# First stage of a decoder kernel: the keys' stacked rows by copies through scratch memory, the queries' alone by matmuls

## The chip, the cores and the metric

The kernel runs as one program on one core of a Trainium2 chip. Five engines matter: TensorE (PE in the profile; its weight loads are PEld), VectorE (DVE), ScalarE (ACT), GpSimd (POOL) and SyncE (SP), which issues the DMAs. The metric is the device time of one execution in microseconds (us), smaller is better. The kernel before takes 4623.94 us, the median of three runs (4618.0 to 4623.95).

## The reference

A small two-layer decoder over 16 sequences of 256 tokens and 256 features. The first layer is a gated linear attention, a banded cross attention of 16 heads of 16 features, and a routed choice of two out of four small encoder layers. The second layer is a causal attention, a gated recurrent mixture, and 32 routed experts. The change stands in the cross attention of the first layer, whose core is:

```python
kband = jnp.concatenate([kblk[:, :, i:i + nb] for i in range(3)], axis=3)
scores = jnp.einsum('bhnqd,bhnkd->bhnqk', qb, kband) * math.sqrt(dk)
scores = jnp.where(valid[None, None], scores, neg)
attn = jax.nn.softmax(scores, axis=-1)
out = jnp.einsum('bhnqk,bhnkd->bhnqd', attn, vband)
```

Queries and keys are rotated by position before it. All of it is in float32.

## The kernel before

The program has four stages one after the other. Stage 1 (0 to 1126 us of the profile) is a loop of eight iterations; each handles two sequences, 512 tokens, through the linear attention, the cross attention and the gate of the first layer. Stage 2 (1126 to 2560 us) runs the chosen encoder layers, 16 iterations; stages 3 and 4 are the second layer. There is no scheduler: each engine's instructions stand in program order in a function of their own, and semaphores link them.

**Stacked rows.** A head has only 16 features. Each of queries and keys is split into a high part, rounded to the type `F32R`, and a low part, the rest, and a score is the sum of three products, high*high + low*high + high*low. The three are put under each other on the partitions, so that one matmul sums them: `stacked_q` holds 16 rows of high, low, high for one head, `stacked_k` high, high, low. Two heads stand side by side, head j=0 from partition 0 and j=1 from partition 64, and their matmuls use two halves of the array. 48 of each 64 rows are used; before, the last 16 are zeros.

**How the stacks are made before.** In stage 1 TensorE moves the rows with 0/1 matrices (`stack_q`, `stack_k`): `stack(n)` is four matmuls of 512 columns into two PSUM banks. There are eight stacks per iteration, queries and keys in turn. ScalarE copies each from PSUM to `stacked_q` or `stacked_k` (VectorE does the first of the keys). In stage 2 the same rows are made without TensorE: the four parts are stored to DRAM (`sp_store_parts`) and loaded again, each of 12 loads filling 16 partitions (`sp_load_stacked`).

**The attention of one iteration** has 16 head pairs. `scores(p)` is four matmuls with the mask and four with the stacks, into one of two pairs of PSUM banks; VectorE reduces them to the negative maximum (`neg_max`, line 391), which frees the banks for pair p+2. After four pairs the maxima are split, turned by TensorE and copied back (`maxT`, line 381). Six pairs later `scores_t(t)` computes the same scores transposed with the maximum subtracted, ScalarE takes the exponential into `prob`, and `values` multiplies by V. At the head of the loop over i, `scores(i)` waits for its stacked rows, and two more stacks follow it for i = 0, 2, 4.

**Where the parts come from.** The keys are ready early in an iteration: ScalarE writes `k_high` (line 739), VectorE `k_low` (line 873), some 20 us before the queries, which depend on the linear attention's output. SP in stage 1 loads the next iteration's inputs once `x1b` and `v` are done and stores the result at the end. `stacked_q` and `stacked_k` lie over buffers of the linear attention: under `stacked_k` are `vs` and `qkT`, last read by the matmuls that end with `o_ps`.

Of the kernel before, what the change touches and what calls it, by code (L numbers as in the profile page):

```python
# [13 lines left out]
P = 128  # L14
# [47 lines left out]
def build(nc, d, out):  # L62
    with ExitStack() as ctx:
# [83 lines left out]
        def attention_signals():  # L147
            return {k: signal(f"att_{k}", n) for k, n in
                    (("input", 1), ("V1", 1), ("high", KT), ("low", KT), ("stacked", STACKS), ("q", STACKS // 2), ("k", STACKS // 2),
                     ("scores", HEAD_PAIRS), ("max", HEAD_PAIRS), ("maxsplit", BATCHES), ("maxturned", BATCHES), ("maxT", BATCHES),  # L150
                     ("scoresT", HEAD_PAIRS), ("exp", UNITS), ("pv", QUADS), ("pvout", QUADS), ("outturned", 2), ("normed", 2),
                     ("oturned", 2), ("oT", 2))}

        def rows_of(j):

            return slice(64 * j, 64 * j + 64)

        def out_of(s, g):
# [8 lines left out]
        def pe_attention(pe, it, a, mask, win, project_out, early_out, stacking=True, beside=None, between=None):  # L167
# [9 lines left out]
            def stack(n):  # L177

                if n % 4 == 0:
                    pe.wait_ge(*a["low"](it, n // 4 + 1))  # L180
                if n >= 3:
                    pe.wait_ge(*a[("q", "k")[n % 2]](it, (n - 2) // 2 + 1))
                high, low, place = ((q_high, q_low, stack_q), (k_high, k_low, stack_k))[n % 2]
                for part, src in enumerate((high, low)):
                    for j in range(2):
                        g = 2 * (n // 2) + j
                        last = pe.matmul(PS[:, STACK_BANK[n] + j, :], place[rows_of(j), part, g % 4, :],
                                         src[rows_of(j), g // 4, :], start=(part == 0), stop=(part == 1))
                last.then_inc(a["stacked"].sem, 1)

            def scores(p):

                s, g, base = p // BLOCKS, p % BLOCKS, 2 * (p % 2)
                if p >= 2:
                    pe.wait_ge(*a["max"](it, p - 1))
                if mask is not None:
                    for half in range(2):
                        for j in range(2):
                            add_mask(base + j, j, half)
                for qt in range(2):  # L200
                    for j in range(2):
                        keys = columns_of(win, qt)
                        last = pe.matmul(PS[:, base + j, slot_of(qt)],  # L203
                                         stacked_q[rows_of(j), g, s * SEQ + qt * P:s * SEQ + (qt + 1) * P],
                                         stacked_k[rows_of(j), g, s * SEQ + keys.start:s * SEQ + keys.stop],
                                         start=(mask is None), stop=(mask is None or qt == 1))
                last.then_inc(a["scores"].sem, 1)

            def scores_t(p):
# [18 lines left out]
                for kt in range(2):  # L228
                    for j in range(2):
                        queries = columns_of(win, kt)  # L230
                        last = pe.matmul(PS[:, bank[j], slot_of(kt)],  # L231
                                         stacked_k[rows_of(j), g, s * SEQ + kt * P:s * SEQ + (kt + 1) * P],
                                         stacked_q[rows_of(j), g, s * SEQ + queries.start:s * SEQ + queries.stop],
                                         start=False, stop=(kt == 1))
# [18 lines left out]
            def turn_max(b, quads):  # L253
# [3 lines left out]
                if b == 0 and stacking:  # L257
                    pe.wait_ge(*a["q"](it, STACKS // 2))
                for qt in range(2):
# [74 lines left out]

        def stack_place(n):

            dst = (stacked_q, stacked_k)[n % 2]
            return dst[:, 2 * (n // 2):2 * (n // 2) + 2, :], PS[:, STACK_BANK[n]:STACK_BANK[n] + 2, :]

        def act_attention(act, it, a, win, scale=1.0, stacking=True, low=None):  # L340
            for n in range(STACKS if stacking else 0):
                if n == 1:
                    continue
                act.wait_ge(*a["stacked"](it, n + 1))
                dst, src = stack_place(n)
                act.activation(dst, src, ACT.Copy).then_inc(a[("q", "k")[n % 2]].sem, 1)

# [22 lines left out]
        def dve_attention(dve, it, a, win, between=None, stacking=True):  # L370
# [79 lines left out]
        def pool_rstd(pool, it, var_ready, rstd_ready, k=1, tiles=TILES, first=0):  # L450
# [20 lines left out]
        stack_q = sb1("stack_q", [P, 2, 4, P], F32R)  # L471
        stack_k = sb1("stack_k", [P, 2, 4, P], F32R)
        wqk = sb1("wqk", [P, KT, 2 * DIM])
# [45 lines left out]
            "kw", "mem", "memory", "hid", "hexp", "hidden", "flux", "fexp", "o_ps", "o", "oturned", "oT", "y",  # L519
            "var", "rstd", "x1", "x1turned", "x1T", "k", "kT", "khigh", "v", "q",  # L520
            "y2", "x1b", "x2", "x2turned", "x2T", "mean", "meanT",
# [7 lines left out]

        stack_stage = [qkT[:, 2 * n:2 * n + 2, :].rearrange("p n (g r) -> p n g r", g=4) for n in range(2)]  # L530
        X1_WEIGHTS = [(wqk, "wqk"), (wvg, "wvg"), (wo, "wo"), (xwq, "xwq"), (xwk, "xwk"), (xwv, "xwv"), (xwo, "xwo"),
                      (wtf1, "wtf1"), (wtf2, "wtf2"), (gate0, "gate0"), (gate0_bias, "gate0_bias"),
                      (decay_bias, "decay_bias"), (btf1, "btf1"), (btf2, "btf2"), (wo_b, "wo_b"),
                      (cosT, "cosT"), (sinT, "sinT"), (stack_stage[0], "stack_q"), (stack_stage[1], "stack_k"),
                      (qk[:, 0:2, :], "pick_head"),
# [17 lines left out]
        def sp_store1(sp, it):  # L553
# [3 lines left out]
            sp.dma_start(columns(xsT["x2"], it, TILES), yT[:, :, :]).then_inc(stored1.sem, 16)  # L557

        def sp_phase1(sp):
            sp.sem_inc(stored1.sem, 32)  # L560
            for dst, name in X1_WEIGHTS:
                sp.dma_start(dst[tuple(slice(None) for _ in dst.shape)], d[name]).then_inc(weights_loaded.sem, 16)  # L562
            sp_load1(sp, 0)
            with sp.Fori(0, PAIRS - 1) as it:
                sp.wait_ge(*one["x1b"](it, 1))
                sp.wait_ge(*one["v"](it, 1))
                sp_load1(sp, it + 1)
                sp_store1(sp, it)
            sp_store1(sp, PAIRS - 1)
            sp.wait_ge(*stored1(PAIRS - 1, 32))  # L570
# [189 lines left out]
        def dve_phase1(dve):  # L760
            dve.wait_ge(weights_loaded.sem, WEIGHTS1)
            link(dve, dve_chain, dve.memset(V1[:, :, :, :], 0.0))
            dve.memset(V1[:, :, :, HD:HD + 1], 1.0)
            for n, dst in enumerate((stack_q, stack_k)):
                dve.tensor_copy(dst[:, :, :, :], stack_stage[n])
            dve.tensor_copy(pick_head[:, :, :].rearrange("p h k -> p (h k)"),
# [14 lines left out]
            with dve.Fori(0, PAIRS) as it:  # L781
# [90 lines left out]
                dve.wait_ge(*one["khigh"](it, 1))  # L872
                dve.tensor_tensor(k_low[:, :, :], kT[:, :, :], k_high[:, :, :].bitcast(F32), ALU.subtract)
                for s in range(2):
# [80 lines left out]
        stored2 = stored1.after(PAIRS)  # L955
        parts_stored = signal("parts_stored", 16 * 4)
        stacked_loaded = signal("stacked_loaded", 16 * 12)
        QK_BANK, V_BANK = (4, 6), (5, 6)
# [1096 lines left out]
def more_layout(f, h, np):  # L2055
# [17 lines left out]
    for n in ("cosT", "sinT"):  # L2073
        h[n] = np.ascontiguousarray(h[n][order[:P]])
    for n, halves in (("stack_q", (0, 1, 0)), ("stack_k", (0, 0, 1))):
        place = np.zeros((P, 2, 4, P), np.float32)
        for b in range(4):
            for j in range(2):
                for m, part in enumerate(halves):
                    for e in range(HD):  # L2080
                        place[ROW_GROUP[b] + HD * j + e, part, b, 64 * j + HD * m + e] = 1.0
        h[n] = place
    window = np.stack([h["window_mask"][:, t, t * (SEQ - WINDOW_KEYS):][:, :WINDOW_KEYS] for t in range(2)], 1)
# [119 lines left out]
```

## Time and profile before

| | |
|---|---|
| median of three runs | 4623.94 us |
| the profiled execution | 4619.48 us, its span 4617.7 us |
| TensorE busy over the span | 3780.1 us (82%), mean granted clock 0.862 |
| VectorE, ScalarE, GpSimd busy | 2417.0, 1396.9, 722.1 us |
| stage 1, 0 to 1126 us | TensorE busy 816.69 us, DMA share 0.07 |
| stage 2, 1126 to 2560 us | TensorE busy 1216.81 us, DMA share 0.63 |

Times in the rows below are counted from the start of the span. A granted clock of 1.00 is the full level of TensorE (2.4 GHz), 0.50 the half level (1.2 GHz). A row of a timeline merges neighbours of one kind: the start of the first, the busy time of all, then the engine, line, operation, out<-in, shapes and count, and in brackets how long the engine was idle before it and what ended that. Where an instruction waits for several semaphores, the releaser named is the last one the profile shows.

### The profile page before, as it was taken

To read this page: it belongs to the slowest core of one execution; us is meant where nothing else is said; L and a number is where in the kernel's file an instruction comes from. 1 tells how busy PE (TensorE), PEld (TensorE's weight loads), DVE (VectorE), ACT (ScalarE), POOL (GpSimd) and SP (SyncE) were. 2 spreads that over 40 slices of the span, in tenths; PEclk is the share of its full clock that TensorE was granted. 3 is DMA by queue.
4 is the path that set the end of the run, shared out by engine and by line. 5 is a ranking of instruction groups with operands and counts; after the bars stand their busy time and mean duration, and the time that the engine had idled before them with its cause. 6 is when DMAs were issued, how large, how long until landed. Compare 5 with 4: busy or idle time off the path is not lost.

```text
span 4617.7 us, 66174 instructions
## 1 busy us (share of the span) xinstructions
PE 3780.1 (82%) x23936; PEld 2992.3 (65%) x23936; DVE 2417.0 (52%) x5229; ACT 1396.9 (30%) x2627; POOL 722.1 (16%) x598
## 2 busy tenths in 40 slices
PE   5777777776688888898898777777759999999995
PEld 3555655555466666676676555555548888888884
DVE  4554555553365556556556344545455555555556
ACT  1333232233234333323432222222223333333331
POOL 0000000000011111111111000000013333333332
PEclk8888888888798998998998866666669999999997
DMA  2000000002665765666575100110030000000001
GB/s 76 10 24 24 18 20 24 24 10 95 119 192 137 153 184 164 144 181 175 134 172 158 37 28 28 41 37 28 29 101 11 14 10 14 10 14 10 14 7 37
DMA packets 143667, 312.43 MB, mean 68 GB/s; under 512 B 19514, under 2 KB 65594, under 8 KB 135362
## 3 DMA queue, kind: packets, MB, share of 16 engines
q1 hardware_dynamic: 143554, 310.73, 24.9%
q8 instruction: 94, 1.54, 0.1%
q14 instruction: 19, 0.16, 0.0%
HBM read 247.22 MB, written 63.47 MB: 67 GB/s over the span
## 4 chain that ended last, share of the span: by engine, by line
issue 66%; PE 26%; POOL 6%; DVE 1%; DMA 1%; SPq 1%; ACT 0%; POOLq 0%; DVEq 0%; ACTq 0%
PE PS L1870 16%; PE PS L1881 8%; POOL rstd L453 1%; POOL k_low L1272 1%; POOL xb L1289 1%; POOL xb L1281 1%; POOL q_low L1272 1%; POOL hvar L1785 1%; POOL xb L928 0%; PE PS L1113 0%; PE PS L1124 0%; SPq L562 0%; PE PS L249 0%; PE PS L1056 0%; DVE neg_max L391 0%
## 5 line engine op out<-in xcount | busy, mean ns | idle before, releaser
L391 DVE TENSOR_REDUCE neg_max<-PS 128x4 f32<-128x1024 f32 (+1 forms) x384 | 429.3, 1132 | 246.9 <-PE PS L203 245.8
L360 ACT ACTIVATE prob<-PS 128x512 f32<-128x512 f32 (+1 forms) x768 | 389.8, 560 | 364.4 <-PE PS L231 363.2
L453 POOL TENSOR_TENSOR rstd<-var_eps,minus_half 128x2 f32<-128x2 f32 (+1 forms) x136 | 103.8, 764 | 2505.7 <-DVE var_eps L442 2505.7
L1952 DVE SCALAR_TENSOR_TENSOR acc<-PS,route,acc 128x256 f32<-128x256 f32 x1088 | 451.3, 477 | 52.3 <-PE PS L1881 47.4
L1993 POOL TENSOR_TENSOR h_low<-hidden_t,h_high 128x512 fp32r<-128x512 f32 x272 | 352.6, 1296 | 735.9 <-ACT h_high L1918 735.9
L1870 PE MATMUL PS<-x_high,w_high 128*128 128x512 f32 x1088 | 427.8, 393 | 26.4 <-DVEq L1971 26.4
L1870 PE MATMUL PS<-x_low,w_high 128*128 128x512 f32 x1088 | 427.5, 393 | 0.0
L1870 PE MATMUL PS<-x_high,w_low 128*128 128x512 f32 x1088 | 424.1, 390 | 0.0
L1943 DVE TENSOR_TENSOR hidden_t<-silu_g,PS 128x512 f32<-128x512 f32 x272 | 187.3, 689 | 435.6 <-ACT silu_g L1916 435.6
L1916 ACT ACTIVATE silu_g<-PS 128x512 f32<-128x512 f32 x272 | 162.8, 599 | 554.0 <-PE PS L1870 554.0
L1881 PE MATMUL PS<-w_high,h_low 128*128 128x256 f32 x1088 | 307.9, 283 | 0.0
L1881 PE MATMUL PS<-w_low,h_high 128*128 128x256 f32 x1088 | 307.8, 283 | 0.0
L1881 PE MATMUL PS<-w_high,h_high 128*128 128x256 f32 x1088 | 306.5, 282 | 0.6 <-POOL h_low L1993 0.6
L1113 PE MATMUL PS<-xnT,w_up 128*128 128x256 f32 x1024 | 229.6, 382 | 22.0 <-ACT xnT L429 22.0
L1870 PEld LDWEIGHTS PS<-x_high,w_high 128*128 128x128 f32 x1088 | 206.0, 189 | 62.3 <-issue 26.5
L203 PE MATMUL PS<-stacked_k,stacked_q 64*128 64x256 f32 (+1 forms) x1536 | 220.2, 374 | 31.9 <-DVE neg_max L391 29.6
L1918 ACT ACTIVATE h_high<-hidden_t 128x512 fp32r<-128x512 f32 x272 | 172.0, 632 | 216.1 <-DVE hidden_t L1943 216.1
L1870 PEld LDWEIGHTS PS<-x_high,w_low 128*128 128x128 f32 x1088 | 205.0, 188 | 44.8
L1113 PEld LDWEIGHTS PS<-xnT,w_up 128*128 128x128 f32 x1024 | 191.9, 190 | 54.4 <-ACT xnT L429 29.6
L1870 PEld LDWEIGHTS PS<-x_low,w_high 128*128 128x128 f32 x1088 | 206.0, 189 | 32.5
L1124 PE MATMUL PS<-w_down,prob 128*128 128x256 f32 x1024 | 223.6, 379 | 0.0
L203 PEld LDWEIGHTS PS<-stacked_k,stacked_q 64*128 64x128 f32 x1536 | 150.3, 230 | 109.8 <-DVE neg_max L391 53.8
(320 smaller groups left out, 7009.8 us busy)
## 6 DMA issues: line engine op xcount, KB each, us to landing
w_down<-in_f_down SPq DMA_DIRECT2D x32, 1408.0 KB, 9.5
w_up<-in_f_up SPq DMA_DIRECT2D x32, 1028.0 KB, 10.7
w_qkv<-in_f_qkv SPq DMA_DIRECT2D x32, 898.0 KB, 12.4
w_out<-in_f_out SPq DMA_DIRECT2D x32, 640.0 KB, 14.4
stacked_q<-scratch_q_high SPq DMA_DIRECT2D x64, 256.0 KB, 8.3
stacked_k<-scratch_k_high SPq DMA_DIRECT2D x64, 256.0 KB, 16.6
w_expert<-in_experts SPq DMA_DIRECT2D x34, 384.0 KB, 3.0
cT<-in_ctxT SPq DMA_DIRECT2D x16, 512.0 KB, 4.8
```

The source lines that it names most:

```text
L203: last = pe.matmul(PS[:, base + j, slot_of(qt)], stacked_q[rows_of(j), g, s * SEQ + qt * P:s * SEQ + (qt + 1) * P], stacked_k[rows_of(j), ...
L360: act.activation(prob[:, n % PROBS, :, 0:win], src, ACT.Exp, scale=scale).then_inc(a["exp"].sem, 1)
L391: dve.tensor_reduce(neg_max[:, h:h + 2, :].rearrange("p h q -> p (h q)"), src, AX.X, ALU.max, negate=True).then_inc(a["max"].sem, 1)
L1113: last = pe.matmul(PS[:, 4 * e + blk // 2, (blk % 2) * SEQ:(blk % 2 + 1) * SEQ], w_up[:, e, ki * DFF + blk * P:ki * DFF + (blk + 1) * P], ...
L1124: last = pe.matmul(PS[:, e, tt * DIM:(tt + 1) * DIM], hidden2(e, ki)[:, tokens(tt)], w_down[:, e, ki * DIM:(ki + 1) * DIM], start=(ki == 0 ...
L1870: last = pe.matmul(PS[:, 2 * (n % 2) + m, :], w[:, j, col:col + INNER], x_half[:, ki, g * TOK:(g + 1) * TOK], start=(ki == 0 and k == 0), ...
L1881: last = pe.matmul(PS[:, 4 + 2 * (n % 2) + t // 2, (t % 2) * DIM:(t % 2 + 1) * DIM], h_half[:, n % SLOTS, tokens(t)], w[:, j, 2 * KT * INN ...
L1916: act.activation(silu_g[:, n % 2, :], PS[:, 2 * (n % 2), :], ACT.Silu).then_inc(four["silu"].sem, 1)
L1918: act.activation(h_high[:, n % SLOTS, :], hidden_t[:, n % 2, :], ACT.Copy).then_inc(four["high"].sem, 1)
L1943: dve.tensor_tensor(hidden_t[:, n % 2, :], silu_g[:, n % 2, :], PS[:, 2 * (n % 2) + 1, :], ALU.mult)\
L1952: last = dve.scalar_tensor_tensor(out=acc[:, tile, :], in0=PS[:, 4 + 2 * (n % 2) + t // 2, (t % 2) * DIM:(t % 2 + 1) * DIM], scalar=route4 ...
L1993: pool.tensor_tensor(h_low[:, n % SLOTS, :], hidden_t[:, n % 2, :], h_high[:, n % SLOTS, :].bitcast(F32), ALU.subtract).then_inc(four["low ...
```

## The change

In stage 1 the keys' stacks are no longer made by matmuls. `stack(n)` makes queries only, four stacks instead of eight; ScalarE copies four; VectorE copies none. SP has a new function at the head of each iteration: it stores `k_high` and `k_low` to scratch memory in eight DMAs of 32 partitions each, waits for all of them and for `o_ps`, and loads `stacked_k` in six DMAs of 16 partitions. TensorE waits for these six after its first two stacks. All score matmuls, in stage 2 too, read the 48 used rows instead of 64. At the start `stack_k` is neither loaded nor cast.

```diff
-STACKS = BLOCKS
-STACK_BANK = (2, 4, 6, 4, 6, 4, 6, 4)
+STACKS = BLOCKS // 2
+STACK_BANK = (4, 6, 4, 6)
...
+        def stacked_rows(j):
+
+            return slice(64 * j, 64 * j + 3 * HD)
...
             def stack(n):
-                if n % 4 == 0:
-                    pe.wait_ge(*a["low"](it, n // 4 + 1))
-                if n >= 3:
-                    pe.wait_ge(*a[("q", "k")[n % 2]](it, (n - 2) // 2 + 1))
-                high, low, place = ((q_high, q_low, stack_q), (k_high, k_low, stack_k))[n % 2]
-                for part, src in enumerate((high, low)):
+                if n % 2 == 0:
+                    pe.wait_ge(*a["low"](it, n // 2 + 1))
+                if n >= 2:
+                    pe.wait_ge(*a["q"](it, n - 1))
+                for part, src in enumerate((q_high, q_low)):
...
-                                         stacked_q[rows_of(j), g, s * SEQ + qt * P:s * SEQ + (qt + 1) * P],
-                                         stacked_k[rows_of(j), g, s * SEQ + keys.start:s * SEQ + keys.stop],
+                                         stacked_q[stacked_rows(j), g, s * SEQ + qt * P:s * SEQ + (qt + 1) * P],
+                                         stacked_k[stacked_rows(j), g, s * SEQ + keys.start:s * SEQ + keys.stop],
...
             if stacking:
                 stack(0)
                 stack(1)
+                pe.wait_ge(*k1_loaded(it, 16 * 6))
...
                 if stacking and i < BLOCKS and i % 2 == 0:
                     pe.wait_ge(*a["q"](it, i // 2 + 1))
-                    pe.wait_ge(*a["k"](it, i // 2 + 1))
                 if i < HEAD_PAIRS:
                     scores(i)
-                if stacking and i < BLOCKS and i % 2 == 0 and 2 + i < STACKS:
+                if stacking and i < STACKS - 2:
                     stack(2 + i)
-                    stack(3 + i)
...
-            if stacking:
-                dve.wait_ge(*a["stacked"](it, 2))
-                dst, src = stack_place(1)
-                dve.tensor_copy(dst, src).then_inc(a["k"].sem, 1)
...
+        def sp_stack_keys(sp, it):
+
+            for name, src, ready in (("k_high", k_high, "khigh"), ("k_low", k_low, "klow")):
+                sp.wait_ge(*one[ready](it, 1))
+                by_block = parts[name].rearrange("(k b r) t -> b r k t", k=KT, b=4)
+                for b in range(4):
+                    sp.dma_start(by_block[b], src[ROW_GROUP[b]:ROW_GROUP[b] + 2 * HD, :, :].bitcast(F32))\
+                        .then_inc(k1_stored.sem, 16)
+            sp.wait_ge(*k1_stored(it, 16 * 8))
+            sp.wait_ge(*one["o_ps"](it, 1))
+            for m, name in enumerate(("k_high", "k_high", "k_low")):
+                by_head = parts[name].rearrange("(b j e) t -> j e b t", b=BLOCKS, j=2)
+                for j in range(2):
+                    first = 64 * j + HD * m
+                    sp.dma_start(stacked_k[first:first + HD, :, :].bitcast(F32), by_head[j]).then_inc(k1_loaded.sem, 16)
...
             with sp.Fori(0, PAIRS - 1) as it:
+                sp_stack_keys(sp, it)
                 sp.wait_ge(*one["x1b"](it, 1))
                 sp.wait_ge(*one["v"](it, 1))
                 sp_load1(sp, it + 1)
                 sp_store1(sp, it)
+            sp_stack_keys(sp, PAIRS - 1)
             sp_store1(sp, PAIRS - 1)
...
-            for n, dst in enumerate((stack_q, stack_k)):
-                dve.tensor_copy(dst[:, :, :, :], stack_stage[n])
+            dve.tensor_copy(stack_q[:, :, :, :], stack_stage)
```

On TensorE, at the head of the attention of stage 1, the order before is this (line 187 is a stack's matmul, 173 the mask, 203 a score; 292 is the wait for V, and waits at a matmul itself are not shown):

```order
L187 MATMUL PS<-q_high,stack_q 128x512 x2
L187 MATMUL PS<-q_low,stack_q 128x512 x2
L187 MATMUL PS<-k_high,stack_k 128x512 x2
L187 MATMUL PS<-k_low,stack_k 128x512 x2
L292 ISA
L173 MATMUL PS<-window_mask,identity_turned 128x2x192 x4
L203 MATMUL PS<-stacked_k,stacked_q 128x192 x4
L187 MATMUL PS<-q_high,stack_q 128x512 x2
L187 MATMUL PS<-q_low,stack_q 128x512 x2
L187 MATMUL PS<-k_high,stack_k 128x512 x2
L187 MATMUL PS<-k_low,stack_k 128x512 x2
L173 MATMUL PS<-window_mask,identity_turned 128x2x192 x4
```

The same place in the changed kernel, on TensorE (line 190 is a stack's matmul, 290 the new wait for the loaded keys, 296 the wait for V, 177 the mask, 206 a score):

```order
L190 MATMUL PS<-q_high,stack_q 128x512 x2
L190 MATMUL PS<-q_low,stack_q 128x512 x2
L190 MATMUL PS<-q_high,stack_q 128x512 x2
L190 MATMUL PS<-q_low,stack_q 128x512 x2
L290 ISA
L296 ISA
L177 MATMUL PS<-window_mask,identity_turned 128x2x192 x4
L206 MATMUL PS<-stacked_k,stacked_q 128x192 x4
L190 MATMUL PS<-q_high,stack_q 128x512 x2
L190 MATMUL PS<-q_low,stack_q 128x512 x2
L177 MATMUL PS<-window_mask,identity_turned 128x2x192 x4
L206 MATMUL PS<-stacked_k,stacked_q 128x192 x4
```

Both begin with two stacks. The second was the first of the keys and is now the second of the queries; behind the first scores stands one stack instead of two, and the new wait stands ahead of them all.

On SP, the loop of stage 1 before (549 to 551 load the next inputs, 555 and 557 store the result):

```order
L564 ISA
L549 ISA
L549 DMA xT<-in_xT 128x2x512
L550 DMA cT<-in_ctxT 128x2x512
L551 ISA
L551 DMA x<-in_x 128x4x256
L555 ISA
L555 DMA scratch_x<-y 128x4x256
L557 ISA
L557 DMA scratch_x2T<-yT 128x2x512
```

The same loop in the changed kernel, on SP (557 is now a store of the keys' parts, 565 a load of stacked rows, 541 to 543 the next inputs, 547 the result's store):

```order
L572 ISA
L557 DMA scratch_k_high<-k_high 32x2x512 x4
L557 DMA scratch_k_low<-k_low 32x2x512 x4
L559 ISA
L565 DMA stacked_k<-scratch_k_high 16x8x512 x4
L565 DMA stacked_k<-scratch_k_low 16x8x512 x2
L541 ISA
L541 DMA xT<-in_xT 128x2x512
L542 DMA cT<-in_ctxT 128x2x512
L543 ISA
L543 DMA x<-in_x 128x4x256
L547 ISA
```

Fourteen DMAs and their waits now stand ahead of the next inputs' loads on the same queue.

## Rows read from the trace of the kernel before

**Rows 1.** Timeline of TensorE, head of the attention, second iteration of stage 1.

```profile
242.06 0.80 PE L187 MATMUL PS<-q_high,stack_q 64*128 64x512 f32 x2 [4.07 <-DVE q_low L374]
...
245.54 0.82 PE L173 MATMUL PS<-window_mask,identity_turned 64*128 64x384 bf16 x4 [1.41 <-DVE stacked_k L386]
...
246.52 0.70 PE L187 MATMUL PS<-q_high,stack_q 64*128 64x512 f32 x2
...
248.28 0.72 PE L173 MATMUL PS<-window_mask,identity_turned 64*128 64x384 bf16 x4
...
249.86 0.50 PE L173 MATMUL PS<-window_mask,identity_turned 64*128 64x384 bf16 x4 [0.66 <-ACT stacked_k L346]
...
250.39 0.42 PE L187 MATMUL PS<-q_high,stack_q 64*128 64x512 f32 x2
...
251.35 0.50 PE L173 MATMUL PS<-window_mask,identity_turned 64*128 64x384 bf16 x4
...
257.19 0.51 PE L173 MATMUL PS<-window_mask,identity_turned 64*128 64x384 bf16 x4
```

**Rows 2.** Timeline of ScalarE, the same iteration.

```profile
219.58 1.06 ACT L739 ACTIVATE k_high<-kT 128x1024 fp32r<-128x1024 f32 x1
...
243.32 1.02 ACT L346 ACTIVATE stacked_q<-PS 128x1024 fp32r<-128x1024 f32 x1 [1.52 <-PE PS L187]
...
255.40 1.02 ACT L346 ACTIVATE stacked_k<-PS 128x1024 fp32r<-128x1024 f32 x1
```

**Rows 3.** Timeline of VectorE, the same iteration.

```profile
220.67 1.23 DVE L873 TENSOR_TENSOR k_low<-kT,k_high 128x1024 fp32r<-128x1024 f32 x1 [3.47 <-ACT k_high L739]
...
244.17 1.23 DVE L386 CAST stacked_k<-PS 128x1024 fp32r<-128x1024 f32 x1 [1.57 <-PE PS L187]
246.78 0.96 DVE L391 TENSOR_REDUCE neg_max<-PS 128x4 f32<-128x768 f32 x1 [1.38 <-PE PS L203]
...
252.10 0.96 DVE L391 TENSOR_REDUCE neg_max<-PS 128x4 f32<-128x768 f32 x1 [0.54 <-PE PS L203]
...
253.31 0.19 DVE L403 TENSOR_TENSOR max_split<-neg_max,max_split 128x32 fp32r<-128x32 f32 x1
...
256.37 0.41 DVE L381 CAST maxT<-PS 128x256 fp32r<-128x256 f32 x1
```

**Rows 4.** Stretches: length, busy PE, PEld, DVE, ACT, POOL; PEclk, DMA share, GB/s.

```profile
243.00:248.70 5.70, 4.29 (x27) 2.59 (x24) 2.18 (x2) 2.04 (x3) 0.00 (x0) 0.50 0.01 3
...
251.00:254.00 3.00, 1.80 (x24) 1.23 (x22) 1.89 (x5) 1.94 (x2) 0.00 (x0) 1.00 0.00 0
...
257.20:290.00 32.80, 30.97 (x494) 24.63 (x490) 12.96 (x22) 17.15 (x41) 0.00 (x0) 1.00 0.01 2
```

**Rows 5.** DMA issues of stage 2's second iteration, 1203 to 1208 us; last: landing.

```profile
scratch_k_low<-k_low SPq DMA_DIRECT2D x1, 512.0 KB, 3.5
```

**Rows 6.** SP's first stacked loads there, then the sixth and its time to landing.

```profile
1236.82 0.80 SPq L1000 DMA_DIRECT2D stacked_q<-scratch_q_high  x2
...
L1000 SPq DMA_DIRECT2D stacked_q<-scratch_q_high x1: 432/432/432, 1239.1 to 1239.1; - x1
...
DMA to landing us min/median/max: 13.0/13.0/13.0
```

**Rows 7.** A stretch inside those loads (columns of rows 4).

```profile
1240.00:1250.00 10.00, 8.63 (x47) 7.26 (x46) 5.68 (x16) 1.36 (x3) 1.27 (x2) 1.00 1.08 119
```

**Rows 8.** TensorE, first use of the next iteration's inputs.

```profile
295.48 7.53 PE L581 MATMUL PS<-wqk,xT 128*128 128x512 f32 x16
```

**Rows 9.** The program's start: a stretch of loading, then VectorE's first rows.

```profile
16.00:18.00 2.00, 0.00 (x0) 0.00 (x0) 0.00 (x0) 0.00 (x0) 0.00 (x0) 1.00 1.06 397
...
19.59 1.76 DVE L762 MEMSET V<- 128x2048 f32 x1 [19.59 <-DMA big<-in_identity_turned]
...
22.03 0.68 DVE L765 CAST stack_k<-qkT 128x1024 fp32r<-128x1024 f32 x1
```

**Rows 10.** All score matmuls of stages 1 and 2: ns min/median/max, first and last start.

```profile
L203 PE MATMUL PS<-stacked_k,stacked_q x1536: 266/382/612, 109.3 to 2553.9; 64*128 64x256 f32 x128, 64*128 64x192 f32 x64
```

More of the change, by code:

```diff
@@ L148, in attention_signals @@
             return {k: signal(f"att_{k}", n) for k, n in
-                    (("input", 1), ("V1", 1), ("high", KT), ("low", KT), ("stacked", STACKS), ("q", STACKS // 2), ("k", STACKS // 2),
+                    (("input", 1), ("V1", 1), ("high", KT), ("low", KT), ("stacked", STACKS), ("q", STACKS),
                      ("scores", HEAD_PAIRS), ("max", HEAD_PAIRS), ("maxsplit", BATCHES), ("maxturned", BATCHES), ("maxT", BATCHES),
@@ L177, in stack @@
             def stack(n):
-                if n % 4 == 0:
-                    pe.wait_ge(*a["low"](it, n // 4 + 1))
-                if n >= 3:
-                    pe.wait_ge(*a[("q", "k")[n % 2]](it, (n - 2) // 2 + 1))
-                high, low, place = ((q_high, q_low, stack_q), (k_high, k_low, stack_k))[n % 2]
-                for part, src in enumerate((high, low)):
+                if n % 2 == 0:
[3 more added lines that the diff above has]
+                for part, src in enumerate((q_high, q_low)):
                     for j in range(2):
-                        g = 2 * (n // 2) + j
-                        last = pe.matmul(PS[:, STACK_BANK[n] + j, :], place[rows_of(j), part, g % 4, :],
+                        g = 2 * n + j
+                        last = pe.matmul(PS[:, STACK_BANK[n] + j, :], stack_q[rows_of(j), part, g % 4, :],
                                          src[rows_of(j), g // 4, :], start=(part == 0), stop=(part == 1))
@@ L231, in scores_t @@
                         last = pe.matmul(PS[:, bank[j], slot_of(kt)],
-                                         stacked_k[rows_of(j), g, s * SEQ + kt * P:s * SEQ + (kt + 1) * P],
-                                         stacked_q[rows_of(j), g, s * SEQ + queries.start:s * SEQ + queries.stop],
+                                         stacked_k[stacked_rows(j), g, s * SEQ + kt * P:s * SEQ + (kt + 1) * P],
+                                         stacked_q[stacked_rows(j), g, s * SEQ + queries.start:s * SEQ + queries.stop],
                                          start=False, stop=(kt == 1))
@@ L257, in turn_max @@
                 if b == 0 and stacking:
-                    pe.wait_ge(*a["q"](it, STACKS // 2))
+                    pe.wait_ge(*a["q"](it, STACKS))
                 for qt in range(2):
@@ L471, in build @@
         stack_q = sb1("stack_q", [P, 2, 4, P], F32R)
-        stack_k = sb1("stack_k", [P, 2, 4, P], F32R)
         wqk = sb1("wqk", [P, KT, 2 * DIM])
@@ L528, in build @@
         turned_stage = big[:, 3, 0:2 * P]
-        stack_stage = [qkT[:, 2 * n:2 * n + 2, :].rearrange("p n (g r) -> p n g r", g=4) for n in range(2)]
+        stack_stage = qkT[:, 0:2, :].rearrange("p n (g r) -> p n g r", g=4)
+        k1_stored = signal("parts_stored", 16 * 8)
+        k1_loaded = signal("stacked_loaded", 16 * 6)
         X1_WEIGHTS = [(wqk, "wqk"), (wvg, "wvg"), (wo, "wo"), (xwq, "xwq"), (xwk, "xwk"), (xwv, "xwv"), (xwo, "xwo"),
@@ L533, in build @@
                       (decay_bias, "decay_bias"), (btf1, "btf1"), (btf2, "btf2"), (wo_b, "wo_b"),
-                      (cosT, "cosT"), (sinT, "sinT"), (stack_stage[0], "stack_q"), (stack_stage[1], "stack_k"),
+                      (cosT, "cosT"), (sinT, "sinT"), (stack_stage, "stack_q"),
                       (qk[:, 0:2, :], "pick_head"),
@@ L872, in dve_phase1 @@
                 dve.wait_ge(*one["khigh"](it, 1))
-                dve.tensor_tensor(k_low[:, :, :], kT[:, :, :], k_high[:, :, :].bitcast(F32), ALU.subtract)
+                dve.tensor_tensor(k_low[:, :, :], kT[:, :, :], k_high[:, :, :].bitcast(F32), ALU.subtract)\
+                    .then_inc(one["klow"].sem, 1)
                 for s in range(2):
@@ L955, in build @@
         stored2 = stored1.after(PAIRS)
-        parts_stored = signal("parts_stored", 16 * 4)
-        stacked_loaded = signal("stacked_loaded", 16 * 12)
+        parts_stored, stacked_loaded = k1_stored.after(PAIRS, 16 * 4), k1_loaded.after(PAIRS, 16 * 12)
         QK_BANK, V_BANK = (4, 6), (5, 6)
@@ L2074, in more_layout @@
         h[n] = np.ascontiguousarray(h[n][order[:P]])
[L2075 to L2082, printed above, removed]
+    place = np.zeros((P, 2, 4, P), np.float32)
+    for b in range(4):
+        for j in range(2):
+            for m, part in enumerate((0, 1, 0)):
+                for e in range(HD):
+                    place[ROW_GROUP[b] + HD * j + e, part, b, 64 * j + HD * m + e] = 1.0
+    h["stack_q"] = place
     window = np.stack([h["window_mask"][:, t, t * (SEQ - WINDOW_KEYS):][:, :WINDOW_KEYS] for t in range(2)], 1)
```

11 lines of the change are left out of this document (3 added, 8 removed).

## The prediction

> **What bounds the kernel now.** I read the profile from the large to the small: the table by stage, then timelines of one iteration of stage 1, engine by engine, then the transfers of stage 2, which already do what is new in stage 1. Stage 1 is a chain: in eight alike iterations each engine waits for another, and what counts is where TensorE stands still or is held up inside the attention. Two stretches differ. From 257.2 to 290 us TensorE is busy 30.97 of 32.8 us [rows 4]: there the pairs are bound by TensorE, and neither VectorE nor ScalarE is near full. Ahead of it, from the first stack at 242.06 to the first transposed group at 257.19 [rows 1], TensorE waits again and again. The first scores start at 245.54, when VectorE's copy of the first keys has ended (244.17 + 1.23 = 245.40, so 0.14 from an end to the next start) [rows 1, 3]. Later scores wait for ScalarE's copies: the one at 249.86 names the copy of keys [rows 1], and the last such copy, begun at 255.40, ends at 256.42 [rows 2], just ahead of the groups that end the stretch. The reader is to see a cycle of stacks, two copies of about 1.02 us, two score groups. The change takes half of it away.
>
> **The change part by part: the head of the attention.** I rebuild the stretch 242.06 to 257.19 with the new order and the old durations. Prices from rows 1 and 3, at half clock (until 248.70): mask and scores 0.98 (245.54 to 246.52), and 1.24 from their start to the maximum's (246.78); one stack 0.88 (246.52 to 248.28 are two). At full clock: 0.53 (249.86 to 250.39), 0.75 (251.35 to 252.10) and 0.48 (250.39 to 251.35 are two). A maximum takes 0.96; with the split behind it 1.40 (252.10 to 253.31 + 0.19); the copy of turned maxima 0.41.
> The two first stacks stay where they are. ScalarE's copy of the first, begun at 243.32, ends at 244.34 [rows 2], so the first scores may start at 244.48 instead of 245.54. Then TensorE: scores 0 at 244.48, stack 2 at 245.46, scores 1 at 246.34, stack 3 at 247.32, scores 2 at 248.20, and with the full clock scores 3 at 248.95. ScalarE's copies are now 2 us ahead and hold nobody. VectorE: maximum 0 at 245.72, 1 at 247.58, 2 at 249.20, 3 at 250.16 with the split until 251.56, 4 at 251.56, 5 at 252.52 to 253.48, the copy of maxima to about 253.8. From maximum 3 on VectorE never waits: it is late next in place of the copies. The first transposed group can start at 253.95, which was 257.19: 3.24 us less. After it TensorE sets the pace as before, so I count the gain as kept. Eight iterations give 8 x 3.24 = 25.9 us.
>
> **The keys' way through memory.** It has to be done by 244.34. `k_high` ends at 219.58 + 1.06 = 220.64, `k_low` at 220.67 + 1.23 = 221.90 [rows 2, 3]. SP issues a DMA each 0.46 us (the sixth load 2.28 us behind the first) [rows 6], so the eight stores are issued from 220.8 to 224.5, the last begun at 224.0. Six loads of the same shape landed 2.28 + 13.0 = 15.3 us after the first was issued [rows 6], while TensorE was busy 8.63 of 10 us, at 119 GB/s [rows 7]; 1.57 MB at that rate are 13.2 us, and 2.1 are left as fixed. Stores of 32 partitions are in no row. From below: fixed 2.1 and 0.3 for the last 0.13 MB behind its issue, landed at 226.4. From above: all 1.05 MB at the loads' rate, 8.8 + 2.1 behind 220.8, landed at 231.7. I take 227.5, the 3.5 us that a store of 0.52 MB from 128 partitions took from issue to landing [rows 5], as the nearest row. The keys are then loaded at 242.9 (241.8 to 247.1): in time by 1.4 us, at the far end late by 2.8. At that end the gain is 0.5 us per iteration.
> On the Trainium skill: the page "DMA: Bandwidth & Descriptors", section "Anatomy of one DMA — SWDGE (gpsimd) path", fits a DMA as 2.0 us plus its bytes at 436 GB/s. By that, as an estimate, the six loads would be there in 5.6 us, the keys ten microseconds early, and the rival of late keys below would be nil. The measured 15.3 us decides, and with it the thin margin.
>
> **SP's queue.** Fourteen issues stand ahead of the next inputs' loads, and behind a wait that ends about 227.5; the loads' issue ends near 230.3. The input loads queue behind the keys' on the same queue, until about 243, and move 1.57 MB; their first reader starts at 295.48 [rows 8], 50 us later. They cost nothing. `o_ps` is reached before `k_high` exists, so this wait is passed.
>
> **The start.** One load of 0.52 MB less at 397 GB/s is 1.3 us, and VectorE starts on the landing of the last [rows 9]; a cast of 0.68 less, some 0.6 in sequence [rows 9]. Together 1.9 us, on the path.
>
> **48 rows.** A score matmul streams the same columns, and the array half is the same; I cost it at nothing, in stage 2 too. From above, that price is the pairing rival's below; from below, a gain has no reason in a row.
>
> **The sum.** 25.9 + 1.9 = 27.8 us, from the profiled execution's 4619.48: 4591.7. That execution lies 4.5 us under the median of the three runs shown (4623.94), so I put the forecast between, at 4594; all times below are on the profiled execution's scale but for this.
>
> **The rivals.**
> *Late keys (B).* Mechanism right, but the stores of 32 partitions near the upper bound: 0.5 to 2.5 us gain per iteration, 4598 to 4614. For it: the loads of 16 partitions ran at 119 GB/s where the start's ran at 397 [rows 7, 9]. Against: the issue of eight stores already spreads them over 3.7 us.
> *The clock takes it back (C).* TensorE fell to 0.50 after 4.07 us of standing still and was at 0.50 from 243.0 to 248.7 [rows 1, 4]. The new stretch has less TensorE work at VectorE's pace: by my rebuild three score groups of 0.75, some 2.3 us in the 3.65 from 250.3 to 253.95. If the clock fell there, the TensorE-bound stretch would begin at half level; 1.4 to 2.9 us lost (half of up to 5.7), 4603 to 4615. Against: 1.80 busy of 3.00 us from 251 to 254 kept 1.00 [rows 4].
> *The keys later than the gain (D), slower.* TensorE is in order, so everything of the attention stands behind the new wait. Past 244.34 + 3.24 + 0.24 (the start's part), at 247.8, each microsecond costs 8. If the stores moved at half the loads' rate, 17.6 + 2.1 + 220.8 = 240.5, the keys would land at 255.9, and the time be 4619.5 + 8 x 8.1 = 4684. For it: no row of a 32-partition store, and 119 GB/s is itself a surprise. Against: the 128-partition stores came in 3.5 us [rows 5].
> *48 rows lose the overlap of the two halves (E), slower.* 1536 score matmuls and as many transposed [rows 10] run two beside each other; one after another, 1536 pairs would cost up to 0.266 us each [rows 10], 409 us, if half is on the path 205: 4797 to 5000. Against: the starting partitions 0 and 64 do not change.
> The Trainium skill's "TensorEngine Tiling (Array Packing)", section "Key Properties", says that a change of the tiling mode drains TensorE; were 48 rows another mode than the masks' 64, that would be the way to E. The trace of before cannot show it, since masks and scores have one form there, 64*128 [rows 1, 10].
>
> **How the numbers follow.** Forecast A (4583 to 4600) 0.62, B 0.15, C 0.09, D 0.09, E 0.05. Within 0.2% (9.2 us) is about what a measurement of this kernel cannot tell from no change. A, half of B and half of C are faster: 0.74. The other halves: 0.12 the same. D and E: 0.14 slower. The range reaches over A, B and most of C, 4579 to 4622, and leaves out D and E and little more; A's own is 4583 to 4600.
>
> **What would show it.** After: the wait for loaded keys ends before ScalarE's first copy; the first scores start 2.4 us after the first stack instead of 3.5, the first transposed group 11.9 instead of 15.1; VectorE is back to back from maximum 3; an iteration is 3.2 us shorter; score matmuls keep their 382 ns. I am wrong if TensorE idles on a DMA ahead of the first mask (B, D), if the granted clock at the first transposed groups is 0.50 (C), or if stage 2 changes (E).

## The result: faster, but by less than half of the forecast

The changed kernel takes 4609.14 us (median of nine runs, 4601.38 to 4620.5), the kernel before 4621.6 beside it (nine runs, 4618.0 to 4623.95): ratio 0.9972, 95% interval 0.9961 to 0.9982. The forecast was 4594. The profiled execution took 4611.22 us, its span 4609.4, mean granted clock 0.853 against 0.862.

Stage 1 did what the prediction says. TensorE's timeline of the changed kernel, second iteration (answers to [rows 1]):

```profile
236.60 0.80 PE L190 MATMUL PS<-q_high,stack_q 64*128 64x512 f32 x2 [4.07 <-DVE q_low L369]
...
238.94 0.82 PE L177 MATMUL PS<-window_mask,identity_turned 64*128 64x384 bf16 x4 [0.26 <-ACT stacked_q L340]
...
244.77 0.50 PE L177 MATMUL PS<-window_mask,identity_turned 64*128 64x384 bf16 x4 [0.51 <-DVE neg_max L382]
...
248.14 0.50 PE L177 MATMUL PS<-window_mask,identity_turned 64*128 64x384 bf16 x4 [0.49 <-DVE maxT L376]
```

VectorE in the same stretch (answers to [rows 3]), and a table by stretch (columns of [rows 4]):

```profile
243.76 1.82 DVE L382 TENSOR_REDUCE neg_max<-PS 128x4 f32<-128x768 f32 x2 [0.67 <-PE PS L206]
...
245.94 1.81 DVE L382 TENSOR_REDUCE neg_max<-PS 128x4 f32<-128x768 f32 x2
247.67 0.41 DVE L376 CAST maxT<-PS 128x256 fp32r<-128x256 f32 x1
```

```profile
245.00:248.10 3.10, 2.25 (x26) 1.44 (x22) 3.03 (x7) 0.00 (x0) 0.00 (x0) 1.00 0.00 0
```

The first scores start 2.34 us behind the first stack, the first transposed group 11.54 behind it (15.13 before, so 3.6 us less). The waits of [rows 1] for ScalarE's copies are gone; VectorE is late next, busy 3.03 of 3.10 us, and the clock stays at 1.00. The keys' transfers, from SyncE's timeline and then the landing times of the `stacked_k` loads:

```profile
215.24 1.75 SPq L557 DMA_DIRECT2D scratch_k_high<-k_high  x4
217.04 1.85 SPq L557 DMA_DIRECT2D scratch_k_low<-k_low  x4
220.54 1.73 SPq L565 DMA_DIRECT2D stacked_k<-scratch_k_high  x4
222.31 0.90 SPq L565 DMA_DIRECT2D stacked_k<-scratch_k_low  x2
```

```profile
DMA to landing us min/median/max: 4.1/8.1/11.9
```

The stores were landed by 220.54, when the first load was issued, and the last load (begun at 222.8) 11.9 us later, at 234.7: 4.3 us before the first mask. The score matmuls' times hardly changed ([rows 10]: 266/382/612):

```profile
L206 PE MATMUL PS<-stacked_k,stacked_q x1536: 268/385/612, 106.0 to 2540.7; 48*128 48x256 f32 x128, 48*128 48x192 f32 x64
```

So the loss lies behind stage 1. The same instructions of both profiled executions, us from the span's start (ScalarE's first `k_high`, then GpSimd's first `q_low` of a stage-2 iteration; the iterations are counted from 0, which starts at "stage 2 entered"):

| | before | after | ahead by |
|---|---|---|---|
| first `k_high` | 82.91 | 80.73 | 2.2 |
| stage 2 entered | 1148.14 | 1121.71 | 26.4 |
| iteration 1 | 1202.26 | 1175.38 | 26.9 |
| iteration 3 | 1374.55 | 1352.37 | 22.2 |
| iteration 6 | 1640.91 | 1618.64 | 22.3 |
| iteration 7 | 1729.66 | 1710.89 | 18.8 |
| iteration 13 | 2262.15 | 2243.27 | 18.9 |
| iteration 14 | 2350.87 | 2335.52 | 15.4 |
| iteration 15 | 2439.62 | 2424.22 | 15.4 |
| end | 4617.7 | 4609.4 | 8.3 |

18 of 26 us are given back: 4.7 in iterations 1 and 2, 3.5 in each of two single iterations (6 and 13), 7 behind the start of iteration 15. The other iterations from 3 to 14 take 88.7 to 88.8 us in both, with the granted clock at 0.50 for 17.1 us of each in both. The kernel before's iteration 5, then the changed kernel's iterations 5 and 6, a common one and a long one, by stretch:

```profile
1552.14:1640.91 88.77, 78.65 (x524) 59.65 (x524) 50.11 (x94) 31.52 (x66) 13.46 (x14) 0.90 0.64 163
...
1530.06:1618.81 88.75, 78.90 (x525) 59.85 (x526) 50.07 (x94) 31.51 (x66) 13.46 (x14) 0.90 0.65 162
1618.81:1711.06 92.25, 81.14 (x525) 61.08 (x526) 51.55 (x94) 31.58 (x66) 13.47 (x14) 0.87 0.59 157
```

The counts of the changed kernel's two are equal; the granted clock of the long one is lower, at 0.50 for 23.9 us instead of 17.1. VectorE's timeline shows where the two part, again the common one first:

```profile
1534.47 0.45 DVE L393 CAST max_split<-neg_max 128x32 fp32r<-128x32 f32 x1
1534.95 1.20 DVE L394 TENSOR_TENSOR max_split<-neg_max,max_split 128x32 fp32r<-128x32 f32 x1
...
1623.23 2.90 DVE L393 CAST max_split<-neg_max 128x32 fp32r<-128x32 f32 x1
1626.16 0.19 DVE L394 TENSOR_TENSOR max_split<-neg_max,max_split 128x32 fp32r<-128x32 f32 x1
```

GpSimd at these moments:

```profile
1533.62 1.26 POOL L1281 TENSOR_TENSOR k_low<-kT,k_high 128x512 fp32r<-128x512 f32 x1
1534.85 2.48 POOL L1290 TENSOR_TENSOR xb<-x,w_out 128x512 f32<-128x512 f32 x2
...
1622.37 1.28 POOL L1281 TENSOR_TENSOR k_low<-kT,k_high 128x512 fp32r<-128x512 f32 x1
1623.59 2.50 POOL L1290 TENSOR_TENSOR xb<-x,w_out 128x512 f32<-128x512 f32 x2
```

A cast of 32 columns takes 0.18 us undisturbed. The first of an iteration begins while GpSimd runs its last subtract. Either it ends with that subtract (0.45), and the next operation is held by the adds (1.20 instead of 0.19); or it ends only with both adds, 1623.23 + 2.90 = 1626.13 against 1623.59 + 2.50 = 1626.09. The two long ones began 0.42 us ahead of the subtract's end, the short ones 0.33 to 0.42: what decides lies within some ten nanoseconds, finer than this trace can tell. The Trainium skill, "SBUF — State Buffer", section "Who interferes with whom", says that the two engines share a pair of ports and that whoever starts first keeps it for its whole instruction. The trace agrees in that the held-up cast ends with GpSimd's work, 0.04 us behind it. In the two long iterations the cast was begun ahead of both adds and still ended behind them; there the measurement decides.

Of the last 7 us, 6.5 are lost between 102 and 150 us behind the start of iteration 15, where no next iteration runs beside it: 2.3 in the last attention and 4.2 in the steps behind it. A stretch of each, from 103.4 and from 133.4 us behind that start, first of the kernel before, then of the changed kernel:

```profile
2543.00:2549.00 6.00, 5.17 (x62) 3.40 (x62) 4.58 (x7) 3.85 (x9) 0.00 (x0) 1.00 0.00 0
2573.00:2583.00 10.00, 8.63 (x43) 7.20 (x42) 6.59 (x14) 2.87 (x6) 3.22 (x3) 1.00 0.00 0
```

```profile
2527.60:2533.60 6.00, 6.00 (x42) 3.68 (x44) 2.87 (x3) 2.76 (x6) 0.00 (x0) 0.50 0.01 3
2557.60:2567.60 10.00, 8.63 (x22) 6.60 (x22) 5.86 (x12) 1.36 (x3) 1.93 (x2) 0.50 0.01 2
```

The reader is to see the full level before and the half level after, with 62 against 42 matmuls in the first stretch and 43 against 22 in the second. So the end, like the long iterations, comes with more time at the half level.

### The profile page after: what moved, and what is told of

Same layout as the page of the kernel before. It is cut to its first block, busy times and chain, and to the rows that moved or that the text cites. A ratio compares the mean times of both kernels' runs of the same rounds, so it can differ in the third digit from the quotient of the medians.

```text
span 4609.4 us, 66021 instructions
## 1 busy us (share of the span) xinstructions
PE 3802.6 (82%) x23808; PEld 3006.5 (65%) x23808; DVE 2405.6 (52%) x5220; ACT 1374.5 (30%) x2603; POOL 722.0 (16%) x598
## 4 chain that ended last, share of the span: by engine, by line
issue 66%; PE 26%; POOL 6%; DVE 1%; SPq 1%; DMA 1%; ACT 0%; POOLq 0%; DVEq 0%; ACTq 0%
PE PS L1879 16%; PE PS L1890 8%; POOL rstd L444 1%; POOL k_low L1281 1%; POOL xb L1298 1%; POOL xb L1290 1%; POOL q_low L1281 1%; POOL hvar L1794 1%; POOL xb L938 0%; PE PS L1122 0%; PE PS L1133 0%; SPq L570 0%; PE PS L252 0%; PE PS L1065 0%; PE PS L225 0%
## 5 line engine op out<-in xcount | busy, mean ns | idle before, releaser
L206 PE MATMUL PS<-stacked_k,stacked_q 48*128 48x256 f32 (+1 forms) x1536 | 226.6, 384 | 27.1 <-DVE neg_max L382 24.4
L1879 PEld LDWEIGHTS PS<-x_low,w_high 128*128 128x128 f32 x1088 | 205.8, 189 | 32.5
L206 PEld LDWEIGHTS PS<-stacked_k,stacked_q 48*128 48x128 f32 x1536 | 155.1, 237 | 110.0 <-DVE neg_max L382 54.1
## 6 DMA issues: line engine op xcount, KB each, us to landing
w_out<-in_f_out SPq DMA_DIRECT2D x32, 640.0 KB, 14.1
```

What stands on the lines that cost most here:

```text
L206: last = pe.matmul(PS[:, base + j, slot_of(qt)], stacked_q[stacked_rows(j), g, s * SEQ + qt * P:s * SEQ + (qt + 1) * P], stacked_k[stacked ...
L1879: last = pe.matmul(PS[:, 2 * (n % 2) + m, :], w[:, j, col:col + INNER], x_half[:, ki, g * TOK:(g + 1) * TOK], start=(ki == 0 and k == 0), ...
```

## The experiments

Two theories. *P, pace*: stage 2 is untouched by the edit; its time depends on when it is entered, since that shifts the clock's falls and that collision by chance. *R, rows*: the score matmuls of 48 rows, stage 2's too, change the granted clock. Ratios are against the kernel before on the same chip; three chips were used (the kernel before: 4628.76 us beside e1 to e4, 4621.09 beside e5 to e8, 4622.94 beside e9 to e11).

**e1: the kernel before, with 48 rows.**

```diff
-  stacked_q[rows_of(j), ...], stacked_k[rows_of(j), ...]
+  stacked_q[stacked_rows(j), ...], stacked_k[stacked_rows(j), ...]
```

> The kernel before with the one edit that its score matmuls of both stages read 48 rows instead of 64; the keys are still stacked by matmuls. Theory P (pace): the 26.3 us that the first stage gained are given back by a second stage that the edit does not slow; its pace goes by the granted clock and by when it is entered. Then this kernel is the kernel before: 4621.6 us within 3 us, first-stage iterations of 136.5 us, second-stage iterations of 88.75 us. Theory R (rows): matmuls of 48 rows change how the clock is granted in the second stage and cost it the 18 us that are missing. Then this kernel takes 18 us more than the kernel before, about 4639 us, all of it after the first stage.

Measured 4672.25 us, ratio 1.0094 (1.0076 to 1.0111): slower by 43.5, more than either theory said. Stage 1 is as before (136.0 us per iteration in the mean, 136.5 before; stage 2 entered at 1148.76). Stage 2's iterations settle at 92.15 us, 23.9 of them at the half level: the cast was long in each from iteration 2 on (all casts of `max_split`, ns; then TensorE's wait for the split):

```profile
L406 DVE CAST max_split<-neg_max x60: 180/181/2929, 1203.7 to 2515.6; 128x32 fp32r<-128x32 f32 x60
...
  PE PS L264: 34.2, 15
```

P falls as the whole story: this kernel enters stage 2 when the kernel before does. The run does not separate rows and collision.

**e2: the changed kernel, 64 rows in stage 2** (`stacked_rows(j)` gives `64 * j` to `64 * j + 64` there; the added rows are filled once).

> The changed kernel, whose second stage reads 64 rows in its score matmuls again (the first stage keeps 48; the sixteen rows more hold zeros on the queries' side, filled once by two transfers at the end of the first stage). Theory R: the second stage gets its 18 us back, about 4591 us. Theory P: no change beyond the spread of the changed kernel's own runs, 4609 us within 9 us, with the same losses at the second stage's entry and end.

4603.1 us, ratio 0.9939 (0.9926 to 0.9952), where the changed kernel had 0.9972. Here the cast was long in 11 of the 13 iterations 2 to 14, and yet these took 89.3 to 90.3 us, 89.8 in the mean, not 92.2; the two without it took 88.8. A long cast thus costs about 1.1 us with 64 rows and 3.4 to 3.5 with 48 (e1, and the two of the changed kernel): with 64 rows the iteration is at the half level for 13.7 or 17.1 us, with 48 rows for 23.9. That speaks for R, but it is not the 18 us that R promised: with so many long casts iterations 2 to 14 took 1165.9 us, more than the changed kernel's 1160.6, and what this run gained lies ahead of them and behind them. The collision had to go first.

**e3 and e4: GpSimd behind the split,** in the changed kernel and in the kernel before.

```diff
   pool.wait_ge(*loaded2["out"](it, 32))
+  pool.wait_ge(*att2["maxsplit"](it, 1))
   for e in range(2):
       last = pool.tensor_tensor(xb[:, 2 * e:2 * e + 2, :], ...
```

> The changed kernel, whose GpSimd waits in the second stage for the first split of the maxima before it adds the biases to the residual (two adds of 2.50 us, L1290). In the changed kernel's profile VectorE's cast of the split took 2.90 us instead of 0.45 in two of sixteen iterations, where it ran into those adds, and these two iterations took 92.25 us instead of 88.75. Theory P with this collision as its trigger: both long iterations go, 7 us less, about 4602 us, and the subtract behind the cast takes 0.19 us instead of 1.20. If the collision is only a symptom and the clock sets the long iterations: 4609 us within 3 us. Theory R says nothing of this edit: no change.

> The kernel before with the same wait of GpSimd for the first split. In its profile no cast is long, so by the collision theory only its runs with a long iteration (4624 against 4618 us) come down: 4618 to 4621 us. With the collisions out of both kernels, what is left of the changed kernel's gain is read from this run against the previous one: 15 us if the collisions cost the changed kernel 7 us, and about 12 us if the clock alone gives the gain back.

4600.1 us (0.9933, 0.9920 to 0.9946) and 4606.2 (0.9949, 0.9936 to 0.9962). Both gain; the kernel before, with 22.6 us, far more than expected, since its common iterations held the held-up subtract: without it they are at the half level for 13.5 to 16.7 us instead of 17.1, and take 87.35 us in the mean instead of 88.75. The changed kernel's do not gain by it: they are at the half level for 16.8 and 20.7 us in turn and take 88.0 and 89.5 us. In e3 the cast still ends with GpSimd's subtract, the subtract behind it takes its undisturbed 0.19 us, and the adds wait 0.35 us:

```profile
1353.06 0.46 DVE L393 CAST max_split<-neg_max 128x32 fp32r<-128x32 f32 x1
1353.55 0.19 DVE L394 TENSOR_TENSOR max_split<-neg_max,max_split 128x32 fp32r<-128x32 f32 x1
```

With the collision gone from both, the changed kernel leads by only 6.1 us, less than the 12 expected: the collision did not hide the gain of stage 1.

**e5 and e6: the square closed.** e5 is e2 with e3's wait, e6 is e1 with it.

> The changed kernel with both edits: the second stage's score matmuls read 64 rows (the first stage's 48), and GpSimd waits for the first split. It closes the square of keys' path (matmuls or copies) and rows (64 or 48), with the collision gone in all four. Theory R, now in this form: with 48 rows the granted clock stays at 0.5 longer at the head of each second-stage iteration (17 to 21 us of an iteration against 13.6 to 14.2), and the iteration is 88.7 us instead of 87.35. Then here it is 87.35, and the time about 4600 - 14 x 1.35 - 5 = 4576 us on the chip of the previous runs. Theory P (only the moment of entry decides): about 4600 us, as the same kernel with 48 rows.

> The kernel before with both edits: 48 rows in all score matmuls, and GpSimd waits for the first split. Theory R: second-stage iterations of 88.7 us and about 4606 + 19 + 5 = 4630 us. Theory P: the entry of the second stage is where the kernel before has it, so iterations of 87.35 us and 4606 us.

4575.74 us (four runs, 4575.48 to 4576.13; ratio 0.9901, 0.9887 to 0.9915) and 4629.39 (1.0018, 1.0009 to 1.0026), close to what theory R had. That e5 hits its 4576 so closely is luck: the expectation was for the chip of e1 to e4. Across the two chips the rows cost 24.4 us (e3 against e5) and 23.2 (e6 against e4) by the times, but 15 and 32 us by the ratios, so the traces are the firmer evidence. Iterations 2 to 14 of stage 2 as one stretch, kernel by kernel: e4 (matmuls, 64 rows), e5 (copies, 64), e6 (matmuls, 48), e3 (copies, 48):

```profile
1289.75:2425.26 1135.51, 1012.22 (x6812) 770.87 (x6812) 636.47 (x1210) 409.21 (x846) 175.86 (x170) 0.92 0.64 165
```

```profile
1259.27:2395.15 1135.88, 1012.54 (x6812) 770.99 (x6812) 636.50 (x1211) 409.26 (x846) 175.59 (x169) 0.92 0.64 165
```

```profile
1290.52:2444.75 1154.23, 1037.74 (x6812) 784.04 (x6812) 638.43 (x1211) 410.13 (x846) 175.49 (x169) 0.89 0.63 163
```

```profile
1260.43:2413.44 1153.01, 1036.35 (x6812) 783.22 (x6812) 638.47 (x1210) 410.08 (x846) 175.77 (x169) 0.89 0.64 163
```

The reader is to see the same 6812 matmuls, 0.92 against 0.89 granted, 1135.7 against 1153.6 us: the rows decide, 18 us in 13 iterations, and the keys' way makes at most 1.2. Each chip has one kernel of 64 rows and one of 48, so the chip is not the cause either. At the end of stage 2 (60 to 165 us behind the start of iteration 15) the half level lasts 20.5 us in the kernel before, e4 and e5, 27.3 in e6, and 37.5 in the changed kernel, e1 and e3; in e2, with its long casts, 27.3. The cleanest pair is iteration 1 of e5 and e3, 1.11 us apart in time. TensorE's stretches, e5 first:

```profile
1176.60:1186.60 10.00, 7.47 (x48) 4.74 (x48) 7.39 (x9) 3.26 (x6) 4.47 (x4) 0.50 0.44 168
1187.00:1192.00 5.00, 4.50 (x52) 2.94 (x52) 3.46 (x4) 3.19 (x7) 0.00 (x0) 1.00 0.00 0
```

```profile
1175.50:1185.50 10.00, 7.45 (x49) 4.73 (x48) 7.40 (x9) 3.26 (x6) 4.49 (x4) 0.50 0.43 168
1185.90:1190.90 5.00, 5.00 (x36) 3.41 (x38) 2.88 (x3) 2.48 (x5) 0.00 (x0) 0.50 0.00 0
```

For ten microseconds both do the same at the half level, 7.47 and 7.45 us busy. Then e5 is granted the full level and e3 is not; it gets it some 6 us later and is by then 2.3 us behind (85.61 against 87.88 us for the iteration). In the kernel before, the sixteen rows were zeros on both sides, in e5 on the queries' side alone; both rise early, so the early rise does not need zeros on both sides; rows that add something to the score were in no run.

**e7 and e8: 64 rows in one kind of score matmul.** `scores` alone and `scores_t` alone, all else e5.

> As the first kernel of this set, but only the row scores (L206) read 64 rows in the second stage; the transposed scores (L234) read 48. By theory R both kinds count alike, half of the gain is left: 4588 us. If only what runs before the clock rises counts, and the row scores come first there, this one is as fast as with 64 rows in both, 4576 us. Theory P: 4600 us.

> The other half: the transposed scores read 64 rows in the second stage, the row scores 48. By theory R with both kinds alike: 4588 us; if the row scores alone decide, 4600 us, as with 48 rows in both. Theory P: 4600 us.

4596.55 us (0.9947, 0.9935 to 0.9959) and 4585.27 (0.9923, 0.9910 to 0.9936). Both lie above e5, so both kinds count; the first missed its 4588 by 8.6 us and is no better than 48 rows in both (0.9933), the second came within 3. Each mixes iterations of 87 to 88 and of 89.5 us, and the runs of e7 spread over 17 us: half of the rows did not bring a steady half of the gain.

**e9: the keys' loads held back,** in e5, behind the second group of transposes.

```diff
   sp.wait_ge(*one["o_ps"](it, 1))
+  sp.wait_ge(*one["x1turned"](it, 2))
```

> The fastest kernel so far (copies, 64 rows in the second stage, GpSimd behind the split; 4575.7 us) with the first stage's key loads held back on SyncE until the second group of transposes of x1 is done: 9.2 us later than now (15.4 us after the start of k_high instead of 6.2). As predicted, the loads have a margin: by the changed kernel's trace the last lands at about 20.9 us and is needed at 24.8. Then it lands at 30.1 us, TensorE waits 5.3 us for it, the first-stage iteration is 133.1 + 5.3 = 138.4 us, and the time 4575.7 + 8 x 5.3 = 4618 us. If the loads are not on the path at all, 4576 us; if the wait is hidden by what TensorE would wait for next (the maxima of VectorE), less than 4600 us.

4608.28 us, 32.5 over e5 (30 by the ratios, as the chip is another). The first mask, second iteration:

```profile
246.56 0.82 PE L177 MATMUL PS<-window_mask,identity_turned 64*128 64x384 bf16 x4 [5.36 <-DMA stacked_k<-scratch_k_low]
```

The wait is 5.36 us, 5.3 expected: the loads were issued 9.4 us later than in e5 and the mask came 5.0 later, so 4.4 us were free. But the iteration came out at 136.5 us against 132.7 in e5, 3.8 longer, not 5.3; seven of these are 26.7, the eighth cost 6.5 by the entry, and with a first `k_high` that came 1.6 earlier stage 2 starts 31.6 later. What absorbed the rest was not looked into.

**e10 and e11: stage 2 entered later,** in e5, by a wait ahead of GpSimd's first subtract.

```diff
+  if first:
+      pool.wait_ge(*att2["high"](it, KT))        # e10
+      pool.wait_ge(*parts_stored(it, 16 * 2))    # e11
```

> The same fastest kernel, whose GpSimd waits before the second stage's first subtract until ScalarE has rounded all four parts: the second stage's stacks start 1.0 us later, once. Theory R: the period is set by what the iteration itself holds, so 4576.7 us. What is left of theory P (the moment of entry moves the granted clock's falls and rises against the work, by several us in sum): somewhere between 4570 and 4590 us, not 1 us.

> The same, with GpSimd waiting before its first subtract until the two rounded parts are stored: the entry is 5 to 6 us later, once. Theory R: 4581 us. Theory P: off that by more than 3 us in either direction.

4576.54 us (0.9899, 0.9884 to 0.9914) and 4582.89 (0.9910, 0.9896 to 0.9923): 0.8 and 7.2 us over e5, which ran on another chip, for an entry 1.0 and 6.2 us later by the trace, counted from the last `k_high` of stage 1. The iteration stays at 87.3 to 87.4 us, as it does in e4 and e9, which enter 31 us later than e5. So nothing is seen of what was left of P.

**The version that beats both** is e5: 4575.7 us, 45 less than the kernel before beside it and, by the ratios, 0.7% (33 us) less than the changed kernel.

## Why the prediction was right and wrong

- *The head of the attention*: right in mechanism, VectorE came late next, as worked out. In size 3.24 us per iteration were forecast. The head gave 3.6; the seven iterations between the first and the last `k_high` took 932.19 us instead of 955.17, 3.28 each. That the two numbers meet is in part luck: 0.3 us were lost again at the end of the iteration, whose last 5.1 us are at the half level, where it was the last 1.7.
- *"After it TensorE sets the pace as before, so I count the gain as kept"*: nearly right for stage 1, where 26.4 us had arrived at the entry of stage 2, of 27.8; the eighth iteration gave only 1.3 by there. Wrong behind it.
- *The start*: 2.2 us instead of 1.9 in these two profiles, which shows little: with the same start the first `k_high` came at 80.9 to 84.7 us in the four profiles of the order before and at 80.3 to 82.0 in the nine of the new one.
- *The keys' way*: right that they are in time; the margin was 4.3 us, not 1.4. Two terms were mis-sized. The stores' landing, counted from the start of `k_high`, was put at 7.9 us (6.8 the lower end) and was 6.4; the six loads were put at 15.3 us, after the rows of stage 2, and took 14.1. Rivals B and D fall with it; in e9 a wait of that kind cost 3.8 us per iteration for 5.4 at the place.
- *"48 rows ... I cost it at nothing, in stage 2 too"*: **the step that failed.** I priced the rows by the duration of a matmul, which stayed (median 382 and 385 ns), and by the overlap of the halves, which stayed too (the row scores' durations add up to 574 us and cover 220 before, 590 and 227 after; rival E falls). I did not ask what they do to the granted clock in stage 2, where an iteration's head runs at half level. In the changed kernel 4.7 us went at the entry (iteration 1: 88.20 us, against 85.61 in e5 and 85.54 in e2 with 64 rows; 20.2 us at the half level against 10.2), two chance collisions cost 3.5 us each instead of 1, and 2.3 us went in the last attention. In its common iterations the rows cost nothing beside the kernel before, 88.75 us in both, with 17.1 us at the half level in both. They show where the subtract is not held up: behind a long cast (e1 against e2), and with GpSimd behind the split (e3 and e6 against e4 and e5). Nor do they always count at the entry: iteration 1 of e1, with 48 rows, took 86.36 us, as e4's 86.28 with 64.
- *Rival C* named the clock, but at the wrong place: in stage 1's head it stayed at 1.00. My sign for being wrong, "if stage 2 changes", came true by a mechanism that no rival of mine held.
- *Open*: why fewer rows keep the clock down longer; the runs show that they do, not how. Open too is the second stay at the half level, 133 to 144 us behind the start of iteration 15, where no scores run and 4.2 us are lost. The changed kernel and e3 have it, e6 with 48 rows has not; from that start to the end they take 2185.2, 2185.5 and 2180.7 us, the kernel before 2178.0 and e5 2178.5. Whether the keys' way or the moment brings it, no run took apart.

## What to carry to other kernels

A matmul that loses rows which add only zeros keeps its duration here, yet TensorE can stay at half clock longer; before trimming, find the stretches with a granted clock of 0.50 in every stage that shares the code, and afterwards compare them at equal instruction counts. A gain in one stage is not yet a gain of the kernel: follow the lead of the same instruction through all stages, and where it drops in steps, look at the one iteration that dropped. When a short operation's time has two values, look at what its neighbour engine runs at that moment; one wait in front of the neighbour may be worth more than the change that was asked for (22.6 us in e4, 12.5 for the change).

## What the runs showed of the hardware

- Reading 48 instead of 64 rows per half left the score matmuls' times alone (268/385/612 ns against 266/382/612) but delayed the rise of the granted clock from 0.50 to 1.00, by some 6 us in the pair above, for equal busy time before it.
- A cast of 128x32 on VectorE took 0.18, 0.45 or 2.9 us, and the subtract behind it 0.19 or 1.20, by what GpSimd ran beside it. TensorE's wait for it came to 13.5 us in the kernel before, 16.5 in the changed kernel and 34.2 in e1.
- Eight stores from 32 partitions, 0.13 MB each, landed 2.0 to 2.3 us after issue, faster than the 3.5 us of one of 0.52 MB from 128 [rows 5]; the last of six loads into 16 partitions, 0.26 MB each, again took 11.9 us ([rows 6]: 13.0).
